# Down's output accumulated into the result by DMA, with eleven output buffers and reordered stores

**Trace summary.** One profiled execution on the slowest core, in us unless ns is written; L12 is line 12 of the kernel. 1 busy time (PEld: TensorE's weight loads), 2 busy tenths in 40 slices (PEclk: granted clock), 3 DMA queues, 4 the chain that ended last, 5 costly groups with the idle time before them and its releaser, 6 DMA issues.

```text
span 2867.7 us, 35645 instructions; the slowest of 8 cores (2825.4 to 2867.7 us)
## 1 busy us (share of the span) xinstructions
PE 2770.2 (97%) x12976; PEld 1259.5 (44%) x12976; DVE 1523.6 (53%) x1767; ACT 695.5 (24%) x810; POOL 109.2 (4%) x209
## 2 busy tenths in 40 slices
PE   5999999998999999999999999998999989999898
PEld 3544444443444444444444444443444434444344
DVE  3332456665665666666666666651223435434575
ACT  3343233333333333333333333310000100000000
POOL 1000000000000000000000000000000000000000
PEclk8999999999999999999999999999999999999999
DMA  9642158567787765657475646679956786678895
GB/s 205 191 152 84 56 115 187 172 177 195 190 187 194 179 201 132 198 167 187 138 199 160 199 137 194 176 238 302 290 158 218 269 289 243 221 273 262 284 339 193
DMA packets 281547, 570.29 MB, mean 199 GB/s; under 512 B 17664, under 2 KB 196128, under 8 KB 253600
## 3 DMA queue, kind: packets, MB, share of 16 engines
q1 hardware_dynamic: 223632, 358.14, 43.6%
q0 software_dynamic: 29520, 151.14, 17.4%
q10 hardware_dynamic: 28224, 58.73, 6.2%
HBM read 341.29 MB, written 205.82 MB: 191 GB/s over the span
## 4 chain that ended last, share of the span: by engine, by line
PE 84%; DMA 9%; DVE 4%; issue 2%; SPq 1%; ACT 1%; DVEq 0%; POOL 0%; ACTq 0%; POOLq 0%
PE ps L368 48%; PE ps L445 10%; PE ps L452 10%; PE ps L304 9%; PE ps L399 5%; DMA y_out<-ot 3%; DMA xt<-x_full 2%; DMA wraw<-wd 1%; DMA t_scr<-wt 1%; DMA f_scr<-FB 1%; PE ps L290 1%; SPq L1102 1%; DMA ys_scr<-xs 1%; PE ps L279 0%; DVE FB L859 0%
## 5 line engine op out<-in xcount | busy, mean ns | idle before, releaser
L368 PE MATMUL ps<-T,wop 128*128 128x512 f16 x2048 | 459.3, 383 | 21.0 <-ACT sA L544 21.0
L368 PE MATMUL ps<-X,wr 128*128 128x512 f16 x2048 | 452.7, 379 | 0.0
L368 PE MATMUL ps<-X,wop 128*128 128x512 f16 x2048 | 452.5, 379 | 0.0
L445 PE MATMUL ps<-Wb,F 128*128 128x512 f16 x1568 | 350.9, 382 | 21.6 <-DVE vB L947 17.3
L452 PE MATMUL ps<-Wb,F 128*128 128x512 f16 x1568 | 348.4, 381 | 0.0
L368 PEld LDWEIGHTS ps<-T,wop 128*128 128x128 f16 x2048 | 201.4, 99 | 269.3 <-issue 33.1
L368 PEld LDWEIGHTS ps<-X,wop 128*128 128x128 f16 x2048 | 200.4, 98 | 241.6
L368 PEld LDWEIGHTS ps<-X,wr 128*128 128x128 f16 x2048 | 200.3, 98 | 241.8 <-issue 0.7
L445 PEld LDWEIGHTS ps<-Wb,F 128*128 128x128 f16 x1568 | 153.5, 98 | 210.2 <-issue 28.2
L399 PE MATMUL ps<-wo,ysT 128*128 128x512 bf16 x1024 | 225.4, 384 | 15.2 <-DVE ot L871 15.2
L452 PEld LDWEIGHTS ps<-Wb,F 128*128 128x128 f16 x1568 | 154.1, 98 | 187.0 <-issue 3.8
(11 more groups left out here) (108 smaller groups left out, 2225.2 us busy)
## 6 DMA issues: line engine op xcount, KB each, us to landing
F<-f_scr SPq DMA_DIRECT2D x98, 1024.0 KB, 6.9
wr<-wgu POOLq DMA_DIRECT2D x64, 1024.0 KB, 7.8
f_scr<-FB SPq DMA_DIRECT2D x64, 896.0 KB, 9.0
f_scr<-SO SPq DMA_DIRECT2D x48, 896.0 KB, 11.3
t_scr<-wt SPq DMA_DIRECT2D x64, 512.0 KB, 9.2
Wb<-t_scr POOLq DMA_DIRECT2D x16, 2048.0 KB, 12.6
Wb<-wd POOLq DMA_DIRECT2D x12, 2048.0 KB, 12.0
xb<-x_full SPq DMA_DIRECT2D x18, 1024.0 KB, 7.7
```

The source lines that it names most:

```text
L368: inst = TE.matmul(bank(2 * pb + h), lhs[:, kt, :], rhs[:, kt, h * 512:(h + 1) * 512], start=bool(first) and kt == 0, stop=(kt == 7), skip ...
L445: inst = TE.matmul(bank(base + t), F_b[2 * p % 4][:, kt, t * P:(t + 1) * P], W[:, kt, :], start=fresh and kt == 0, stop=False, skip_group_ ...
```

**Starting point.**

| what | value |
|---|---|
| time, median of 3 | 2870.21 us (2869.38 to 2870.25) |
| profiled execution, span of its slowest core (core 0) | 2867.7 us |
| spans of the eight cores | 2825.4 to 2867.7 us |
| TensorE busy | 2770.2 us (97%) |
| VectorE busy | 1523.6 us (53%) |
| ScalarE busy | 695.5 us (24%) |
| DMA over the span | 570.29 MB, mean 199 GB/s |

**Task.**

```python
def reference(x, W_in, W_out, log_A, W_dt, b_dt, w_gate, w_up, w_down, s_gate, s_up, s_down):
    # x (4, 4096, 2048) f32; w_gate, w_up (2048, 8192) int8; w_down (8192, 2048) int8
    xn = _layernorm(x)
    xp = xn @ W_in.T
    dt = softplus(xp @ W_dt.T + b_dt)
    a = exp(dt[..., None] * -exp(log_A))
    ys = associative_scan(a * ys_prev + xp)        # along the positions
    attn = ys @ W_out.T
    gate = silu((xn @ w_gate) * s_gate)
    up = (xn @ w_up) * s_up
    ffn = ((gate * up) @ w_down) * s_down
    return x + attn + ffn
```

**Modification.** There is no `r_scr` any more: the W_out stage stores x + attention straight to `y_out`, and Down adds its scaled tile with a DMA on the GpSimd queue that accumulates (`accum_op=ALU.add`). VectorE's second addition per tile, the 64 reloads and their waits are gone, and ScalarE issues no transfers in Down. Output buffers go from five to eleven (six more in the space of `xt`). Each weight load of 2 MB is cut into four of 512 KB, the later two of which wait for half a product more; output transfers and weight loads are interleaved on the one queue. In the gate stage SyncE issues the load `wraw` ahead of all stores of `f_scr`, the stores 6, 4 and 5 ahead of the scan's loads, and the stores 3 and 1 one group later.

```diff
--- before.py
+++ after.py
@@ -51,7 +51,7 @@
 SGS = list(range(2, 14)) + [g for g in range(14, 62) if g % 4]
 SCAN_AT = {g: k for k, g in enumerate(SGS)}
 NXT = 6
-NOT = 5
+NOT = 11
 
 
 def ys_done(k):
@@ -117,7 +117,6 @@
     wo_scr = nc.dram_tensor("wo_scr", [NQ, P, NE, QW], BF16, kind="Internal").ap()
     f_scr = nc.dram_tensor("f_scr", [7, 7, P, 16, QW], F16, kind="Internal").ap()
     t_scr = nc.dram_tensor("t_scr", [4, 4, P, 16, QW], F16, kind="Internal").ap()
-    r_scr = nc.dram_tensor("r_scr", [TR, DM], F32, kind="Internal").ap()
 
     SY, VE, AC, TE, GP = nc.sync, nc.vector, nc.scalar, nc.tensor, nc.gpsimd
 
@@ -174,6 +173,7 @@
     F_b = [at(f"F{i}", 172032 + 8192 * i, [P, 8, QW], F16) for i in range(3)]
     F_b.append(at("F3", 81920, [P, 8, QW], F16))
     ot.append(at("ot4", 196608, [P, QW], F32))
+    ot += [at(f"ot{5 + i}", 198656 + 2048 * i, [P, QW], F32) for i in range(6)]
     acc_a = at("acc_a", 0, [P, 2, 2, 4, QW], F32)
     acc_b = at("acc_b", 32768, [P, 2, 2, 4, QW], F32)
     vA = at("vA", 65536, [P, 4, QW], F32)
@@ -409,9 +409,9 @@
                 base = set_b if k in (1, 3, 5) else set_a
                 W = Wb[b[(0, 1, 0, 2, 0, 1, 3)[k]]]
                 if k == 0:
-                    TE.wait_ge(s_wl[b[0]], 16 * (qi + 1))
+                    TE.wait_ge(s_wl[b[0]], 64 * (qi + 1))
                 elif k == 1:
-                    TE.wait_ge(s_wl[b[1]], 16 * (qi + 1))
+                    TE.wait_ge(s_wl[b[1]], 64 * (qi + 1))
                 elif k == 2:
                     TE.wait_ge(s_wv, 4 * qi + 2)
                 elif k == 4:
@@ -579,27 +579,12 @@
         for n in range(64):
             q, tt = n // 16, n % 16
             AC.wait_ge(s_r, n + 1)
-            AC.dma_start(out=r_scr[tt * P:(tt + 1) * P, q * QW:(q + 1) * QW],
+            AC.dma_start(out=y_out[tt * P:(tt + 1) * P, q * QW:(q + 1) * QW],
                          in_=ot[n % 4][:, :]).then_inc(s_ot[n % 4], 16)
             if n in (16, 32):
                 act_wo(n // 16 + 1)
 
-    def act_r(o):
-        row, col = out_tile(o)
-        i = (64 + o) % NXT
-        AC.dma_start(out=xt[i][:, :], in_=r_scr[row:row + P, col:col + QW]).then_inc(s_xt[i], 16)
-
-    def act_y(o):
-        row, col = out_tile(o)
-        AC.wait_ge(s_o, o + 1)
-        AC.dma_start(out=y_out[row:row + P, col:col + QW], in_=ot[o % NOT][:, :]
-                     ).then_inc(s_oy[o % NOT], 16)
-
     def act_down():
-        for i in range(4):
-            AC.wait_ge(s_ot[i], 16 * 16)
-        for o in range(NXT):
-            act_r(o)
         for qi in range(7):
             set_a = 4 * (qi % 2)
             for k in range(7):
@@ -613,19 +598,11 @@
                         AC.wait_ge(s_us, 12 * qi + t + 1)
                     dst = vB if k == 2 else vA
                     AC.activation(out=dst[:, t, :], in_=bank(set_a + t), func=AF.Copy).then_inc(s_sn, 1)
-                if qi in OUT_Q and k in (1, 4, 5, 6):
-                    for t in range(4):
-                        o = outs_before(qi, k, t)
-                        act_y(o)
-                        if o + NXT < 64:
-                            act_r(o + NXT)
             if qi == 0:
                 for t in range(4):
                     AC.wait_ge(s_d, 24 + t + 1)
                     AC.activation(out=acc_a[:, 0, 1, t, :], in_=bank(set_a + t),
                                   func=AF.Copy).then_inc(s_q0c, 1)
-        for i in range(NOT):
-            AC.wait_ge(s_oy[i], 16 * len(range(i, 64, NOT)))
 
     def act_prog():
         act_front()
@@ -876,8 +853,8 @@
     def dve_wops(qi, which):
         b = w_slots(qi)
         if which == 0:
-            VE.wait_ge(s_wl[b[2]], 16 * (qi + 1))
-            VE.wait_ge(s_wl[b[3]], 16 * (qi + 1))
+            VE.wait_ge(s_wl[b[2]], 64 * (qi + 1))
+            VE.wait_ge(s_wl[b[3]], 64 * (qi + 1))
             VE.tensor_sub(out=Wb[b[2]][:, :, :], in0=Wb[b[3]][:, :, :],
                           in1=Wb[b[2]][:, :, :]).then_inc(s_wv, 1)
         elif which == 1:
@@ -898,10 +875,7 @@
     def dve_out(o):
         row, col = out_tile(o)
         buf = ot[o % NOT][:, :]
-        i = (64 + o) % NXT
-        vchain(VE.tensor_mul(out=buf, in0=buf, in1=sdb[:, col:col + QW]))
-        VE.wait_ge(s_xt[i], 16 * ((64 + o) // NXT + 1))
-        VE.tensor_add(out=buf, in0=buf, in1=xt[i][:, :]).then_inc(s_o, 1)
+        VE.tensor_mul(out=buf, in0=buf, in1=sdb[:, col:col + QW]).then_inc(s_o, 1)
 
     def dve_tile(qi, k, t):
         set_a, set_b = 4 * (qi % 2), 4 * (1 - qi % 2)
@@ -914,7 +888,7 @@
                 VE.wait_ge(s_ot[o], 16 * 16)
             elif o == 4:
                 VE.wait_ge(s_so[1], 16 * 16)
-            else:
+            elif o >= NOT:
                 VE.wait_ge(s_oy[o % NOT], 16 * (o // NOT))
         buf = ot[o % NOT][:, :]
         if k == 6:
@@ -999,16 +973,47 @@
         GP.dma_start(out=wo_scr[q, :, 4 * e:4 * e + 4, :], in_=woT[q, :, 4 * e:4 * e + 4, :]
                      ).then_inc(s_woc, 16)
 
-    def pool_W(qi, role):
+    def pool_W(qi, role, c):
         slot = w_slots(qi)[role]
         inner = (0, 2, 1, 3)[role]
         m = ORD_Q[qi]
-        if qi:
-            GP.wait_ge(s_d, 28 * (qi - 1) + (20, 24, 28, 28)[role] - (4, 4, 4, 0)[role])
         src = {0: wd[0, 0], 1: wd[1, 0], 2: wd[1, 1], 3: t_scr[3], 4: t_scr[0], 5: t_scr[1],
                6: t_scr[2]}[m]
-        GP.dma_start(out=Wb[slot][:, :, :].rearrange("p k c -> p (k c)"),
-                     in_=src[inner].rearrange("p k c -> p (k c)")).then_inc(s_wl[slot], 16)
+        half = 8 + 2 * role + c // 2
+        if qi == 0:
+            GP.wait_ge(s_at, 20 + 8 * role + 2 * c)
+        elif half % 2 == 0:
+            GP.wait_ge(s_d, 28 * (qi - 1) + 2 * half)
+        else:
+            GP.wait_ge(s_dh, 7 * (qi - 1) + half // 2 + 1)
+        GP.dma_start(out=Wb[slot][:, 4 * c:4 * c + 4, :].rearrange("p k c -> p (k c)"),
+                     in_=src[inner][:, 4 * c:4 * c + 4, :].rearrange("p k c -> p (k c)")
+                     ).then_inc(s_wl[slot], 16)
+
+    def pool_y(qi, k, t):
+        o = outs_before(qi, k, t)
+        row, col = out_tile(o)
+        GP.wait_ge(s_o, o + 1)
+        GP.dma_start(out=y_out[row:row + P, col:col + QW], in_=ot[o % NOT][:, :],
+                     accum_op=ALU.add).then_inc(s_oy[o % NOT], 16)
+
+    def pool_down():
+        for i in range(4):
+            GP.wait_ge(s_ot[i], 16 * 16)
+        for qi in range(7):
+            if qi in OUT_Q:
+                for t in range(4):
+                    pool_y(qi, 1, t)
+            for role in range(4):
+                for h in range(2):
+                    if qi < 6:
+                        pool_W(qi + 1, role, 2 * h)
+                        pool_W(qi + 1, role, 2 * h + 1)
+                    if qi in OUT_Q and role >= 1:
+                        pool_y(qi, role + 3, 2 * h)
+                        pool_y(qi, role + 3, 2 * h + 1)
+        for i in range(NOT):
+            GP.wait_ge(s_oy[i], 16 * len(range(i, 64, NOT)))
 
     def pool_prog():
         GP.dma_start(out=wdt_s[:, :], in_=wdtT[:, :]).then_inc(s_cstg, 16)
@@ -1038,10 +1043,9 @@
         GP.wait_ge(s_f1, 32 * 16)
         GP.wait_ge(s_wts, 16 * 64)
         for role in range(4):
-            pool_W(0, role)
-        for qi in range(1, 7):
-            for role in range(4):
-                pool_W(qi, role)
+            for c in range(4):
+                pool_W(0, role, c)
+        pool_down()
 
 
 
@@ -1148,24 +1152,23 @@
                 if at_u + 2 == u:
                     sp_dt(seg)
         for g in range(NG):
-            if g and g % 4 == 0:
-                sp_f(g // 4 - 1, 1)
-                sp_f(g // 4 - 1, 3)
             sp_wraw(g)
             if g == 1:
                 sp_dt(4)
-            if g % 4 == 2:
-                sp_f(g // 4, 0)
+            if g and g % 4 == 0:
+                sp_f(g // 4 - 1, 6)
+                sp_f(g // 4 - 1, 4)
+                sp_f(g // 4 - 1, 5)
             if g in (0, 1) or g in SCAN_AT:
                 k = {0: -1, 1: 0}.get(g, SCAN_AT.get(g, -1) + 1)
                 if 0 <= k < NS:
                     sp_scan_loads(k)
-            if g and g % 4 == 0:
-                sp_f(g // 4 - 1, 6)
-                sp_f(g // 4 - 1, 4)
-                sp_f(g // 4 - 1, 5)
             if g > 1 and g % 4 == 1:
+                sp_f(g // 4 - 1, 3)
+                sp_f(g // 4 - 1, 1)
                 sp_f(g // 4 - 1, 2)
+            if g % 4 == 2:
+                sp_f(g // 4, 0)
         SY.wait_ge(s_ysd, ys_done(NS - 1))
         SY.wait_ge(s_m, 14 * 63 + 4)
         sp_ysT(0)
@@ -1182,7 +1185,7 @@
         SY.wait_ge(s_wts, 16 * 64)
         sp_xt(4)
         sp_xt(5)
-        for m in (1, 3, 6, 4, 5):
+        for m in (6, 4, 5, 3, 1):
             sp_f(15, m)
         for n in range(NXT, 64):
             sp_xt(n)
```

**Predicted.** TensorE, 97% busy, was taken to bound the kernel. Savings of 18 (gate stage) + 15 (Down) + 5 (W_out) + 12 (clock) = 50 us gave 2820 us, range 2798 to 2848 us.

**Effect.** Run time went up by 1.4%.

The changed kernel takes 2911.7 us against 2870.2 us for the kernel before, a ratio of 1.0141 (95% interval 1.0121 to 1.0161). It is slower. The 2911.7 us is the median of all executions; this ratio, and every time and ratio from here on, counts only executions in which neither die was slowed by a lowered clock, and by these the changed kernel takes 2910.1 us and the kernel before 2870.2. TensorE's work is the same; its idle time has moved and grown.

A forecast was written before the change was run, and what follows sets the result against it.

The forecast's parts named there:

- TensorE bounds the kernel, and its idle time is what can be won: Whole kernel: TensorE is 97% busy; the change can give back its idle time and what the clock loses around it.
- Eleven buffers and one addition less remove the 17.3 us wait of Down behind an output store: Down: eleven buffers cover a 35.37 us store landing, VectorE loses one addition per tile; 15 of 17.3 us should go.
- The new order of stores and loads saves 18 of 21.0 us in the gate stage: Gate stage: the new order takes an f_scr store and a wraw load out of the chain's way, saving 18 us.
- W_out gives 5 of 15.2 us: W_out: the order of its last stores changes but most of the burst stays; 5 of 15.2 us idle saved.
- The clock gives 12 us back: Slowest core's clock, mean 0.987: a third of the 37 us it costs, 12 us, returns with the idle time.
- The way to the slower side: Down's last three passes: slower accumulating transfers delay weights queued behind them, some 20 us each; 2880 us, slower at 0.07.

**Why the prediction was wrong.**

**Main cause.** The 64 accumulating output transfers, placed in the queue of the weight loads, keep the weights of the next pass from landing. With everything else of the change kept and plain stores in place of the accumulation, the kernel takes 2849.7 us and not 2910.1: those 60 us are more than the whole loss of 40. In the changed kernel TensorE waits 64.0 us, in three stalls of about 21 us, for a weight combination whose last piece lands some 30 us after its issue (15.6 to 17.8 us with plain stores). The accumulation by itself isn't enough: with all 64 kept, but the weights loaded whole and, in two of the three passes, through a queue of their own, the kernel takes 2859.0 us. Down's matmuls, in the mean of the eight cores, span 697.6 us before, 740.4 after, 685.1 with plain stores and 685.2 in that last version.

**How it works, as far as shown.** Three things come together at the end of each pass that makes outputs.

- An accumulation takes about 29 engine-us of the transfer engines (28.9 in the mean of the cores, from two kernels that differ on GpSimd's queue in the outputs alone; engine-us are microseconds of one of the 16 engines). A plain store on that queue takes 11.0, and the difference measured directly is 18.7 (17.2 to 20.9). The store and the reload that it replaced took 26.3 together on the slowest core (24.6 to 27.5 over the cores). So the sum of bytes falls, and the sum of engine time doesn't; but the surplus for each tile is small, and it matters more where the transfers stand. Cutting the weight loads adds 326 engine-us in the mean.
- Before, outputs had a queue of their own and only five buffers, so they lagged and the weights went past them: from 2310 to 2340 us the weights got 41.4% of the engines with 4.19 MB, the outputs and reloads 9.6% with 0.87 MB. Now outputs stand in the weights' queue, with eleven buffers to fill it. Issuing two outputs later at the pass end took 14 us off the wait. Whole weight loads in the shared queue still landed 39 us after their release, 2881.4 us in all. No run changed the number of buffers alone, so its part in the loss stays open.
- The weights were cut into pieces whose packets are 3.7 KB. A queue of its own for the pieces brought nothing (2909.3 us); the same queue with whole loads of 14.3 KB a packet took the wait away and gave 2859.0 us. Queues with work took turns by packets: 588, 658 and 657 packets in 30 us for F, weight pieces and accumulations, and 72, 73 and 73 packets in 5 us of the run with whole loads, where the weights got two thirds of the bytes. So small packets mean few bytes. The Trainium skill ("DMA: Bandwidth & Descriptors", Queues, rings and completion order) says that an engine goes round its queue rows by packets; the three counts agree with that. That the packet size is the reason why whole loads got through is the reading that fits both runs; a run that changes the packet size and nothing else (not the release, nor the number of transfers) wasn't made.

The cut does little by itself: the kernel before with split and late loads took 2867.3 us, ratio 1.0018 (0.9991 to 1.0045), with Down 8.7 us longer in the mean of the cores.

**Steps of the prediction.**

- *TensorE bounds the kernel, and its idle time is what can be won.* Right, and it cuts both ways: that idle time is also where the loss appeared.
- *Eleven buffers and one addition less remove the 17.3 us wait of Down behind an output store.* That wait is gone on every core. The version with plain stores, 0.65% faster than the kernel before, shows this gain; how much of it comes from leaving the residual out was not separated.
- *The new order of stores and loads saves 18 of 21.0 us in the gate stage.* Wrong. Alone in the kernel before it gave 2866.6 us, ratio 0.9998. In the changed kernel the slowest core still waited 19.5 + 3.9 us there; over the eight cores the waits fell only from 117 to 91 us. The step looked at the two transfers in the chain and not at what the moved stores would now stand ahead of: a load of raw weights two groups further on, which took 19.7 and 23.2 us, where the slow load of the chain before had taken 13.5.
- *W_out gives 5 of 15.2 us.* The core that had 15.2 us has 0.6 left, but the core that is slowest now went only from 7.4 to 7.2 us.
- *The clock gives 12 us back.* Wrong in sign: the slowest core's mean granted clock fell from 0.987 to 0.979. In the three stretches of some 50 us that hold the stalls it was 0.83, 0.80 and 0.82, and 1.00 in the passes ahead of them; with plain stores the mean was 0.990.
- *The way to the slower side: accumulation is dearer than reload and store, stands ahead of the weights, some 20 us at each of three passes, 2880 us at a chance of 7%.* This is what happened, 64.0 us in three waits, and it was priced well per stall and badly as a chance. The failed step of the forecast is that its sum had no term for it: the sum put the cost of the moved outputs and of the smaller, later weight loads behind them at nothing, and Down grew by 43 us (697.6 to 740.4 us in the mean of the cores). The trace before showed that the slack which the accumulations needed wasn't there on the slowest core: its engines were 97% busy in the stretches around the two pass ends, at 337 and 322 GB/s, and the outputs issued from 2310 to 2340 us took 32 us to land.

```profile
2320.00:2380.00 60.00, 51.50 (x227) 22.50 (x226) 32.64 (x43) 3.26 (x6) 1.58 (x3) 0.91 0.97 337
2620.00:2680.00 60.00, 49.67 (x217) 21.65 (x216) 29.51 (x44) 1.72 (x3) 1.58 (x3) 0.91 0.97 322
...
y_out<-ot ACTq DMA_DIRECT2D x6, 256.0 KB, 31.7
```

(The last three figures of the first two lines are the granted clock, the busy share of the transfer engines and GB/s.) Cores 1, 3, 5 and 7 had 73 to 81% in the first of these stretches, and they stalled as long after the change. The 2880 us also set the three stalls against gains in the gate stage which never came.

**What to carry to other kernels.**

When an operation moves from an engine into a transfer, price it in time on the transfer engines and not in bytes, and place it on the timeline of the queue that it joins: what will wait behind it, and how full are the engines there. Where they are full, a separate queue with large packets for the loads that TensorE needs is a form of priority (2859.0 us here, and 2910.1 with small loads behind the outputs); neither half of it did as much alone (2909.3 us for the separate queue in two passes, 2881.4 us for the whole loads). Few buffers for unimportant outputs may work the same way, which no run tested alone. And a reorder of one queue saves only what it does not push onto the next load in the same queue.

**What the hardware showed that was not expected.**

- An accumulating transfer of 256 KB from SBUF onto DRAM took 18.7 engine-us more than a plain one (17.2 to 20.9 over the cores), about 29 against 11.
- Three busy queues got 588, 658 and 657 packets in the same 30 us, though their packets held 7.3, 3.7 and 1.8 KB. The Trainium skill ("DMA: Bandwidth & Descriptors", Issuing engines are not separate DMA queues) says that starting transfers from several engines saves only the time of issue. Here the measurement differs: with the whole weight loads of two passes on a second queue the kernel took 2859.0 us, and with all of them on the shared one, behind the accumulations, 2881.4 us.
